# Second attention: slots, banks and engines of the last batch behind its exponentials

**Profiler page.** The page is one execution under the profiler, slowest core; times in us unless marked ns, Lnnn a source line. Parts: engine busy times, 40 slices in busy tenths (PEclk is TensorE's granted clock), DMA queues, the critical chain, the costliest instruction groups (busy, mean ns, idle before and its releaser), DMA issues.

```text
span 3126.7 us, 75383 instructions
## 1 busy us (share of the span) xinstructions
PE 3013.9 (96%) x27909; PEld 2052.0 (66%) x27909; DVE 2484.9 (79%) x6763; ACT 2006.7 (64%) x3709; POOL 1672.0 (53%) x1512
## 2 busy tenths in 40 slices
PE   6999999999999989999999999999999999999994
PEld 4666666666666646666666667777777777777773
DVE  6888888888888865666666668888888888888882
ACT  4666666666566665666666647777777777777773
POOL 2555555555555544444444445666666666666664
PEclk9999999999999999999999999999999999999997
DMA  5454444444444432322232234444444444444440
GB/s 176 128 143 147 140 137 135 142 130 141 133 140 133 144 94 78 72 78 78 75 75 78 72 117 135 137 137 144 142 139 142 143 141 141 137 137 137 141 126 30
DMA packets 360385, 382.56 MB, mean 122 GB/s; under 512 B 101312, under 2 KB 268864, under 8 KB 360000
## 3 DMA queue, kind: packets, MB, share of 16 engines
q1 hardware_dynamic: 358848, 376.04, 40.1%
q10 hardware_dynamic: 1152, 1.52, 0.2%
HBM read 242.16 MB, written 118.49 MB: 115 GB/s over the span
## 4 chain that ended last, share of the span: by engine, by line
PE 74%; POOL 8%; DVE 7%; issue 7%; ACT 3%; DMA 1%; SPq 0%; POOLq 0%; DVEq 0%; ACTq 0%
PE bank_down L2300 4%; PE bank_pairs L2179 4%; PE bank_score L1581 4%; PE bank_pairs L2182 3%; PE bank_down L2579 3%; PE bank_down L2580 3%; PE bank_down L2581 3%; PE bank_score L2204 3%; PE bank_pairs L2579 3%; PE bank_pairs L2193 3%; PE bank_pairs L2581 3%; PE bank_pairs L2580 3%; PE bank_proj L2164 3%; PE bank_proj L2166 3%; PE bank_proj L2165 3%
## 5 line engine op out<-in xcount | busy, mean ns | idle before, releaser
L2529 DVE TENSOR_TENSOR f_gl<-f_act,f_gh 128x512 f16<-128x512 f32 x256 | 280.4, 1096 | 238.5 <-ACT f_act L2449 238.3
L1896 ACT ACTIVATE f_gh<-bank_pairs 128x512 f32<-128x512 f32 x512 | 304.0, 594 | 243.1 <-PE bank_pairs L2182 243.0
L2108 DVE CUSTOM_DVE_ANT_0 b_junk<-bank_score,b_mask 128x256 bf16<-128x256 f32 x1024 | 390.2, 418 | 41.9 <-issue 41.3
L1414 DVE TENSOR_TENSOR a_linked<-a_prob,a_mask 128x1024 f32<-128x1024 f32 x256 | 358.3, 1400 | 0.6 <-ACT a_prob L1209 0.6
L2000 POOL TENSOR_TENSOR f_xb<-f_gh 128x512 f32<-128x512 f32 x256 | 335.5, 1310 | 36.1 <-ACT f_gh L1896 35.9
L2444 ACT ACTIVATE f_gh<-bank_pairs,s_f_b 128x512 f16<-128x512 f32 x256 | 175.4, 685 | 246.4 <-PE bank_pairs L2581 246.4
L1984 POOL TENSOR_TENSOR b_nw_root<-b_nw_var,b_minus_halves 128x2 f32<-128x2 f32 x128 | 112.4, 878 | 402.8 <-DVE b_nw_neg_mean L2049 402.8
L1209 ACT ACTIVATE a_prob<-bank_down 128x1024 f32<-128x1024 f32 x256 | 258.9, 1011 | 106.6 <-PE bank_down L1495 100.7
L1407 DVE TENSOR_REDUCE a_neg_max<-bank_pairs 128x4 f32<-128x1024 f32 x256 | 307.2, 1200 | 1.2 <-PE bank_pairs L1508 1.2
L1902 ACT ACTIVATE bank_pairs<-bank_pairs 128x512 f32<-128x512 f32 x512 | 305.7, 597 | 0.0
L2579 PE MATMUL bank_down<-s_w,f_gh 128*128 128x256 f16 x1024 | 279.1, 273 | 2.2 <-ACT a_prob L1209 1.4
(11 more groups left out here) (279 smaller groups left out, 9398.1 us busy)
## 6 DMA issues: line engine op xcount, KB each, us to landing
qk_scratch<-a_qk SPq DMA_DIRECT2D x128, 256.0 KB, 2.2
qk_scratch<-b_qk SPq DMA_DIRECT2D x128, 256.0 KB, 2.3
a_stack_a<-qk_scratch SPq DMA_DIRECT2D x192, 128.0 KB, 2.9
a_stack_b<-qk_scratch SPq DMA_DIRECT2D x192, 128.0 KB, 2.9
first_rows<-qk_scratch SPq DMA_DIRECT2D x192, 128.0 KB, 2.8
f_gl<-qk_scratch SPq DMA_DIRECT2D x192, 128.0 KB, 2.8
a_x_sb<-x_t SPq DMA_DIRECT2D x64, 256.0 KB, 2.8
a_adj_sb<-adj_t SPq DMA_DIRECT2D x64, 256.0 KB, 2.9
```

Source lines behind the costliest of these rows:

```text
L1414: nc.vector.tensor_tensor(linked[:, k], prob[:, k], mask[:, be[1] % 2].unsqueeze(1).to_broadcast([P, 2, NT * N]), ALU.mult).then_inc(link_ ...
L1896: nc.scalar.activation(prob[:, he], score_t[s].rearrange("p t n -> p (t n)"), ACT.Exp, scale=ALPHA).then_inc(exp_done, 1)
L2108: last = nc.vector.tensor_tensor_reduce(junk[:, s, it], score[s][:, it], mask[:, i, it], -1.0, 3e38, ALU.add, ALU.min, neg_max[:, i, col:c ...
L2529: nc.vector.tensor_tensor(gl[:, bu[1] % 2, f], act32[:, f % 2], gh[:, bu[1] % 2, f], ALU.subtract).then_inc(low_done, 1)
```

**Old kernel.**

- time, median of 3 runs: 3125.26 us (3124.63 to 3125.66)
- profiled execution, its span: 3126.7 us
- TensorE busy: 3013.9 us, 96%
- VectorE busy: 2484.9 us, 79%
- ScalarE busy: 2006.7 us, 64%
- GpSimd busy: 1672.0 us, 53%
- last GpSimd operation, 3108.86 us: 1.26 us

**Computes.**

```python
q, k, v = heads(f @ Wq), heads(f @ Wk), heads(f @ Wv)       # 8 heads of 32
e = einsum('whqd,whkd->whqk', q, k)
e = where(e >= 0, e, 0.2 * e)
attn = softmax(where(adj[:, None] > 0, e, -9e15), axis=-1)
h = einsum('whqk,whkd->whqd', attn, v)                      # heads, side by side
out = layernorm(h, g1, b1)
out = concatenate([out, f], axis=-1) @ Wffn.T
out = layernorm(out, g2, b2)
return out + f
```

**Patch.** The last batch (number 63) gets a second table, `LAST`, for its stages behind the exponentials. Its last two value products stand in one slot. Its transposed heads go to the bank `score0`, its transposed norm to `score1`, its output product to `proj`. Its `out_x` waits for the value projection instead of `hl`. For it alone, the shift of the second norm is added to the residual by GpSimd (`res_raised`), and the factor and that sum are two VectorE operations instead of three GpSimd ones. The text of `out_x` moves behind that of `turn_sum`.

```diff
@@ -1636,12 +1636,22 @@
           "evac": 40, "evac_sums": 39, "turn_sum": 40, "rinv": 41, "turn_heads": 43, "hs": 43, "stats0": 44, "z1": 45, "turn_z": 46, "hh": 46, "hl": 47,
           "out_x": 47, "out": 48, "y": 49, "stats1": 50, "z": 52, "affine": 53, "store": 55}
     STEPS_TAIL = AT["store"] // H
+    LAST = {"sums1": 38, "turn_sum": 39, "evac": 38, "turn_heads": 39, "rinv": 40, "hs": 40, "stats0": 40, "out_x": 40, "z1": 41,
+            "turn_z": 41, "hh": 42, "res": 42, "hl": 43, "out": 43, "y": 44, "stats1": 44, "z": 45, "affine": 46, "store": 48}
+
+    def is_last(b):
+
+        return number(b) == B - 1
 
     def due(t, h, stage_name):
 
+        if stage_name in LAST:
+            b = back(t, LAST[stage_name] // H)
+            if LAST[stage_name] % H == h and exists(b) and is_last(b):
+                return b
         at = AT[stage_name]
         b = back(t, at // H)
-        return b if at % H == h and exists(b) else None
+        return b if at % H == h and exists(b) and not (stage_name in LAST and is_last(b)) else None
 
     def head_due(t, h, stage_name):
 
@@ -1657,6 +1667,13 @@
             if at % H == h and exists(b):
                 return b, k
         return None
+
+    def values_due(t, h):
+
+        half = half_due(t, h, "values")
+        if half and is_last(half[0]) and half[1] >= 2:
+            return [half, (half[0], 3)] if half[1] == 2 else []
+        return [half] if half else []
 
     def head_count(b, h, k=0):
 
@@ -1743,6 +1760,18 @@
         score_t = [banks[f"pair{i}"][:].rearrange("p (t n) -> p t n", t=NT) for i in range(2)]
         heads_t = banks["heads"][:].rearrange("p (c n) -> p c n", c=DC)
         sums_t, proj, back_bank = banks["sums"], banks["proj"], banks["back"]
+
+        def heads_of(b):
+
+            return banks["score0"] if is_last(b) else back_bank
+
+        def turned_of(b):
+
+            return banks["score1"] if is_last(b) else back_bank
+
+        def out_of(b):
+
+            return proj if is_last(b) else back_bank
 
         prep = sem("prep")
         stack_set = sem("stack_set")
@@ -1800,6 +1829,7 @@
         root_chain = [sem(f"root_chain{i}") for i in range(2)]
         z_ready = sem("z_ready")
         affine = sem("affine")
+        res_raised = sem("res_raised")
 
         SEEDS = 2
         ROOTS = 2
@@ -1925,7 +1955,7 @@
                         act.wait_ge(z_turned, count(bf, 1, 1))
                         if (n := after(back(bf, 1), 1, 1)) is not None:
                             act.wait_ge(out_done, n)
-                        nc.scalar.activation(hh[:].rearrange("p c n -> p (c n)"), back_bank[:], ACT.Copy).then_inc(hh_ready, 1)
+                        nc.scalar.activation(hh[:].rearrange("p c n -> p (c n)"), turned_of(bf)[:], ACT.Copy).then_inc(hh_ready, 1)
                     if bg := due(t, h, "z"):
                         i = bg[1] % 2
                         act.wait_ge(root_chain[1], count(bg, ROOTS, ROOTS))
@@ -1998,6 +2028,10 @@
                             pool.wait_ge(sums_done, n)
                         pair = prob[:, 2 * k:2 * k + 2]
                         nc.gpsimd.tensor_tensor(half_sum[:, 2 * k:2 * k + 2], pair[:, :, 0:N], pair[:, :, N:2 * N], ALU.add).then_inc(half_done, 1)
+                    if number(t) == B - 1 + LAST["stats1"] // H and h == LAST["stats1"] % H:
+                        i = (B - 1) % 2
+                        pool.wait_ge(res_loaded[i], past["res_loaded"] + B // 2 * 16)
+                        nc.gpsimd.tensor_tensor(res[:, i], res[:, i], vrow[:, 1:2].to_broadcast([P, NT, D]), ALU.add).then_inc(res_raised, 1)
                     if bg := due(t, h, "stats0"):
                         root(bg, 0, z1_ready)
                     if bg := due(t, h, "stats1"):
@@ -2009,7 +2043,8 @@
                             pool.wait_ge(added, n)
                         nc.gpsimd.tensor_tensor(far[:, ba[1] % RING], any_link[:, i].unsqueeze(1).to_broadcast([P, NT, N]), linked[:, i],
                                                 ALU.subtract).then_inc(far_ready, 1)
-                    if bz := due(t, h, "affine"):
+                    bz = due(t, h, "affine")
+                    if bz and not is_last(bz):
                         i = bz[1] % 2
                         pool.wait_ge(z_ready, count(bz, 1, 1))
                         if number(bz) == 0:
@@ -2052,7 +2087,7 @@
                 if True:
                     if bf := due(t, h, "hl"):
                         dve.wait_ge(hh_ready, count(bf, 1, 1))
-                        nc.vector.tensor_tensor(hl[:].rearrange("p c n -> p (c n)"), back_bank[:], hh[:].rearrange("p c n -> p (c n)"),
+                        nc.vector.tensor_tensor(hl[:].rearrange("p c n -> p (c n)"), turned_of(bf)[:], hh[:].rearrange("p c n -> p (c n)"),
                                                 ALU.subtract).then_inc(hl_ready, 1)
                     for j, name in enumerate(("q", "k")):
                         if bp := due(t, h, name + "_lo"):
@@ -2064,7 +2099,7 @@
                         dve.wait_ge(out_done, count(bg, 1, 1))
                         if (n := after(back(bg, 2), 1, 1)) is not None:
                             dve.wait_ge(z_ready, n)
-                        nc.vector.tensor_tensor(y[:, i], back_bank[:].rearrange("p (t n) -> p t n", t=NT),
+                        nc.vector.tensor_tensor(y[:, i], out_of(bg)[:].rearrange("p (t n) -> p t n", t=NT),
                                                 out_row[:].unsqueeze(1).to_broadcast([P, NT, D]), ALU.add).then_inc(y_ready, 1)
                     if bx := due(t, h, "xl"):
                         r = bx[1]
@@ -2129,7 +2164,7 @@
                         if (n := after(back(bv, 2), 1, 1)) is not None:
                             dve.wait_ge(z1_ready, n)
                         nc.vector.tensor_tensor(hs[:, i].rearrange("p t (h d) -> p (t h) d", h=H),
-                                                back_bank[:].rearrange("p (th d) -> p th d", d=DH),
+                                                heads_of(bv)[:].rearrange("p (th d) -> p th d", d=DH),
                                                 rinv[:].rearrange("p t c a -> p (t c a)").unsqueeze(2).to_broadcast([P, NT * H, DH]),
                                                 ALU.mult).then_inc(hs_ready, 1)
                     if bg := due(t, h, "stats0"):
@@ -2155,6 +2190,16 @@
                         nc.vector.tensor_scalar(mask[:, i], adj_sb[:, i], 0.0, NEG, ALU.is_le, ALU.mult).then_inc(mask_ready, 1)
                     if bg := due(t, h, "stats1"):
                         norm_stats(bg, 1, y[:, bg[1] % 2], y_ready)
+                    bz = due(t, h, "affine")
+                    if bz and is_last(bz):
+                        i = bz[1] % 2
+                        dve.wait_ge(z_ready, count(bz, 1, 1))
+                        dve.wait_ge(affine, count(back(bz, 1), AFF, AFF))
+                        nc.vector.tensor_tensor(z[:, i], z[:, i], vrow[:, 0:1].to_broadcast([P, NT, D]), ALU.mult).then_inc(affine, 1)
+                        dve.wait_ge(affine, count(bz, AFF, 1))
+                        dve.wait_ge(res_raised, 1)
+                        dve.wait_ge(out_stored[i], past["out_stored"] + uses(back(bz, 2), 2) * 16)
+                        nc.vector.tensor_tensor(z_out[:, i], z[:, i], res[:, i], ALU.add).then_inc(affine, AFF - 1)
 
             return slot, first_constants
 
@@ -2240,15 +2285,17 @@
                         last.then_inc(proj_done, 1)
                     if bv := due(t, h, "turn_heads"):
                         pe.wait_ge(heads_out, past["heads_out"] + count(bv, 1, 1))
+                        if is_last(bv):
+                            pe.wait_ge(max_done, B * H)
                         if exists(back(bv, -4)):
                             pe.wait_ge(any_ready, count(back(bv, -4), 1, 1))
                         if exists(back(bv, -2)):
                             pe.wait_ge(max_low, past["max_low"] + count(back(bv, -2), 1, 1))
-                        elif (n := after(back(bv, 1), 1, 1)) is not None:
-                            pe.wait_ge(y_ready, n)
+                        elif not is_last(bv):
+                            pe.wait_ge(y_ready, count(back(bv, 1), 1, 1))
                         for it in range(NT):
                             for c in range(DC):
-                                last = nc.tensor.transpose(back_bank[:, it * D + c * P:it * D + (c + 1) * P],
+                                last = nc.tensor.transpose(heads_of(bv)[:, it * D + c * P:it * D + (c + 1) * P],
                                                            heads_sb[:, c, it * P:(it + 1) * P], ident[:])
                         last.then_inc(heads_turned, 1)
                     if bg := due(t, h, "turn_z"):
@@ -2256,13 +2303,15 @@
                         pe.wait_ge(z1_ready, count(bg, 1, 1))
                         for c in range(DC):
                             for tt in range(NT):
```

(28 more changed lines are left out.)

**Predicted.** The bound was taken to be a chain of single operations after the last exponential, with two batches in it. Gains of 8.5 us up to `z`, 8.1 by the last sum, less half a microsecond, gave 3117.6 us, range 3115.0 to 3120.2.

**Outcome.** New time over old: 0.9978, so close to no change.

Ten executions of each kernel give a ratio of 0.9978 (95% interval 0.997 to 0.9986): a saving of 0.22%, which on 3126.73 us is 6.9 us, between 4.4 and 9.4. The median of the ten is 3120.26 us (3117.31 to 3125.64) against 3126.73 us (3124.24 to 3133.72) for the kernel before in the same series; the two medians lie 6.47 us apart. So one execution differs from the next by several microseconds, about as much as the change is worth, and the seven kernels of this study, each with one trace, are compared by a stretch that is cut out of the trace: from the end of the last exponential to the end of the last operation.

A forecast was written before the change was run, and what follows sets the result against it.

The forecast's parts named there:

- The heads 4.3 us earlier: After the last exponential: with its own banks, batch 63's heads are normalised near 3085.3, 4.3 us earlier than 3089.66.
- slip by a few tenths: Batch 62's output comes a few tenths of a microsecond later, as batch 63's transposes stand ahead of it.
- The output product at full clock: Batch 63's output: feature half no longer waits for the norm, clock holds; 5.24 us becomes half of 2.89, transposes save 0.4.
- strongest way to the other side: Clock falls anyway before batch 63's output: 12 slow matmuls and slow transposes give back about 2 us; time 3119.5 us.
- VectorE's two operations gain nothing: End of chain: VectorE's product waits for batch 62's affine on GpSimd; last sum 5.5 us behind the root, was 5.1.
- The half microsecond taken off: End of the program: half a microsecond deducted from the 8.1 us gain for two last stores close together and slips.
- faster by over 0.2%: Whole kernel: faster by over 0.2% had chance 0.74, within 0.2% 0.23, slower 0.03.

**Why the prediction came out right, and where its reasons were off.**

**The main cause, as measured.** The change saves 6.9 us (interval 4.4 to 9.4; 0.22%) by ten executions of each kernel, 8.16 us by the stretch from the last exponential to the last operation in the traces (30.11 to 21.95 us). It is the shortening of one chain at the end of the program, in two large pieces: batch 63's heads are normalised 5.26 us behind the last exponential and not 9.65, because their transposes and division now stand in the engines' order ahead of batch 62's output and second norm; and the output product takes 1.58 us behind its input and not 5.24, because its feature half (`out_x`, 12 matmuls) runs early, which takes 12 of its 24 matmuls out of the chain and fills a pause, and TensorE stays at full clock (1.00 instead of 0.53). Both were undone singly: with the old slots but the new banks the division came at 9.65 us again and the stretch was 24.62 us; with the feature half put back behind `hl` the stretch was 25.83 us. The pieces do not simply add up: with the old slots VectorE's last two operations no longer wait for batch 62, so 2.85 of the lost microseconds come back. Two pieces were not undone singly: no run has the new slots without the new banks, or the last two value products in two slots.

**The heads 4.3 us earlier.** Held: the trace has 4.39 us. The prediction put the lost time down to batch 62's hold on the `back` bank; with banks of its own, batch 63's transposes were to stand ahead of batch 62's output. The bank is only part of the reason. The run with banks of its own and the old slots did not move the division at all (9.65 us), since TensorE's transposes still stood behind batch 62's output and the division behind batch 62's `y` and norm on VectorE. The new order moves it; that the new banks are needed for that order follows from the code and was not run. Batch 62's output was to slip by a few tenths for this; its `y` starts 7.60 us behind the last exponential where it was 7.61, so it did not slip.

**The output product at full clock.** Held: 24 matmuls in 5.24 us at a clock of 0.53 became 12 in 1.58 us at 1.00, 3.66 us saved where 3.8 were forecast, and the transposes in this chain gave 0.45 where 0.4 were. The prediction expected the clock to hold "with shorter idle" and did not say what shortens it. That batch 63 follows batch 62 closely was not enough: with the feature half put back behind `hl`, all else the same, TensorE idled 2.16 us ahead of the transpose and fell to half clock for it and for most of the product. The feature half is not only work taken out of the chain; it fills the pause. The forecast named a falling clock as its strongest way to the other side and priced it at 2 us, with 12 matmuls behind `hl`; no run shows that case. With 24 behind `hl` the loss was 3.88 us, 2.6 of them the clock's. In part the held clock may be luck: once TensorE stood still, the clock fell after 1.2 us in one trace and after 5.4 us in another, so one execution does not show what a pause of 1.41 or of 2.16 us costs each time.

**VectorE's two operations gain nothing.** Held as a sum, loose as a statement. For the end of the chain the forecast was 5.5 us where it was 5.1 (called "behind the root" there; both figures count from the start of `z`, one step later), and the trace has 5.44 instead of 5.10: on GpSimd batch 63's root stands ahead of batch 62's affine, which so holds VectorE back until 4.0 us behind the end of the root and its shift (3092.77 to 3096.77). The words "gain nothing" hide two effects that cancel. Alone on the kernel before, VectorE's part cut the stretch from `z` to the end by 2.5 us; put back on GpSimd in the kernel after, the last batch's factor, shift and residual cost 2.32 us; and with the root issued behind batch 62's affine the stretch fell by another 2.17 us, to 19.78. The Trainium skill, "GPSIMD Engine Reference", section "3.1 Elementwise — side-by-side cycle accounting", holds GpSimd 1.96 times slower than VectorE on a float32 `tensor_tensor` of 2,048 elements; here, on 512 elements for each partition, it is 1.26 to 0.69 us, 1.8 times, which is near it.

**The half microsecond taken off.** The two last stores now stand close together, and this was to cost up to 0.5 us with other slips. The time from the last operation to the end of the span went from 16.6 to 16.8 us, and it is 16.2 to 16.6 in the five other kernels, of which one also ended with two stores close together (16.6). So the runs show a few tenths for it at most.

**The time itself.** Forecast was 3117.6 us, 7.7 less than the 3125.26 known then. The median is 3120.26, 0.06 above the top of the range of 3115.0 to 3120.2, while the kernel before came out 1.5 us higher too, at 3126.73, in the longer series. So the forecast of 7.7 is better held against the saving, 6.9 us with an interval of 4.4 to 9.4. It lies inside, and so does the sum without the half microsecond taken off (8.1, where the traces have 8.16): the executions cannot tell the two apart. Nor do they settle the forecast that the kernel is faster by over 0.2%: 0.22% was measured, with an interval of 0.14% to 0.30%. That series also shows what the range left out: single executions of one kernel differ by up to 9.5 us, and in the two profiles 3.72 us had arisen before the first changed operation mattered.

**What to carry to other kernels.**

At the end of a pipelined program the last item runs alone, and every wait on its predecessor is in the open: read its chain piece by piece, and ask of each engine's order, not only of each buffer, what still stands ahead of it. A bank of its own did nothing for the division until the slots moved. When an item is moved forward on one engine, look at what it now blocks there: 2.2 us were lost because a root that had to wait was put ahead of three operations that were ready. And work that depends on nothing late can be worth more than its own length if it fills a pause of TensorE: 12 matmuls, 1.3 us long, were worth 3.88 us here, in one execution.

**What the runs showed of the hardware.**

With the feature half of batch 63's output put back behind `hl`, TensorE idled 2.16 us ahead of the transpose, and the clock was at its lower level when the transpose ran (1.08 us, where it takes 0.63 at full clock). In the kernel after, pauses of 0.84 and 1.41 us left both the transpose and the product at full clock. In the kernel before, the pause ahead of that transpose was 5.03 us.

The length of a pause alone does not tell whether the clock falls. Behind batch 63's transposed heads in the kernel before with VectorE's part alone, it was full for 1.2 us without a matmul and then at half; behind the last matmul of the kernel after, it stayed full for 4.7 us (for each stretch: us, busy of PE, PEld, DVE, ACT and POOL, granted clock, DMA share, GB/s):

```profile
3086.80:3088.00 1.20, 0.00 (x0) 0.00 (x0) 1.03 (x6) 0.00 (x0) 0.47 (x1) 1.00 0.19 72
3088.10:3091.80 3.70, 0.00 (x0) 0.03 (x1) 1.22 (x7) 2.18 (x4) 2.44 (x5) 0.50 0.00 0
```

```profile
3089.55:3094.20 4.65, 0.00 (x0) 0.00 (x0) 1.93 (x8) 1.09 (x2) 2.25 (x4) 1.00 0.00 0
```

In the other traces the clock fell 2.0 to 5.4 us after the last matmul ahead of such a pause.

A VectorE operation on two columns, which takes 0.17 us all 128 times in the kernel before (two norms for each of the 64 batches, 0.168 to 0.171), took 0.83 us when a GpSimd operation was running: in the run with batch 63's root issued behind batch 62's affine, the operation that writes `b_nw_var` started at 3089.78 while GpSimd's last affine operation ran until 3090.58, and it ended at 3090.61. So `z` came 3.89 us behind `y` there and not 3.23. Not every VectorE operation is held up so: in the same trace the one that gathers the norm's sums, at 3088.61, took its usual 0.75 us while GpSimd's sum with the shift ran. The Trainium skill, "SBUF — State Buffer", section "SBUF: two separate sides", tells of a pair of ports that VectorE in some modes and GpSimd lock against each other for a whole instruction; the times here agree, though no run took the two apart to show that the ports are the cause.
